# Splitting the next chunk's first two x on ScalarE and VectorE instead of GpSimd

## The diff under test

The splits of the next chunk's batches 0 and 1 (`split_x(c + 1, 0)` and `split_x(c + 1, 1)`, each a copy to fp32r and a subtraction on 128x512) leave GpSimd's program. The copy goes to ScalarE, behind the copies of s tiles 1 and 2, the subtraction to VectorE, behind the splits of s tiles 2 and 3. Batches 2 and 3, and batch 1 of chunk 0, stay on GpSimd.

```diff
@@ GpSimd, body(c, attend)
                 split_x(c, 3)
-                if c + 1 < CHUNKS:
-                    pool.wait_ge(x_loaded, 16 * NT * (c + 2))
-                    split_x(c + 1, 0)
-                    split_x(c + 1, 1)
                 if attend:
@@ ScalarE
+            def x_copy(c, b):
+
+                act.wait_ge(x_loaded, 16 * NT * (c + 1))
+                act.wait_ge(left_ready, LEFT_JOBS * (c - 1) + 2 * (b + 3))
+                act.activation(xh[:, b, :, :], xraw[:, :, b * D:(b + 1) * D], ACT.Copy).then_inc(x_hi, 1)
@@ ScalarE, body(c, attend), in the loop over the s tiles t
                     if attend and t == 2:
                         for i in range(ET):
                             u_copy(c - 1, i)
+                    if c + 1 < CHUNKS and t in (1, 2):
+                        x_copy(c + 1, t - 1)
@@ VectorE
+            def x_split(c, b):
+                dve.wait_ge(x_hi, CB * c + b + 1)
+                dve.tensor_tensor(xl[:, b, :, :], xraw[:, :, b * D:(b + 1) * D],
+                                  xh[:, b, :, :].bitcast(F32), ALU.subtract).then_inc(x_lo, 1)
@@ VectorE, body(c, attend)
                 s_add(c, 2)
                 s_split(c, 2)
+                if c + 1 < CHUNKS:
+                    x_split(c + 1, 0)
                 s_add(c, 3)
                 s_split(c, 3)
+                if c + 1 < CHUNKS:
+                    x_split(c + 1, 1)
```

## The computation

```python
x = _layernorm(x + _L0_gnn_ref(x, adj, alpha, w, d, fc_w, fc_b), axis=-1)
x = _layernorm(x + _L1_gnn_ref(x, W_lin, W_val, a, W_out, adj, src, dst), axis=-1)

def _L0_gnn_ref(x, adj_mx, alpha_train, w, d, fc_in_w, fc_in_b):
    x0 = x
    h = jnp.einsum('bnd,ed->bne', x, fc_in_w) + fc_in_b
    alph = jax.nn.sigmoid(alpha_train)[:, None]
    w_eff = w * jnp.clip(d, 0.0, 1.0) @ w.T
    for _ in range(8):                                  # dt = 1/8
        ax = jnp.einsum('nm,bmd->bnd', adj_mx, h)
        f = alph * 0.5 * (ax - h) + h @ w_eff - h + x0
        h = h + dt * f
    return h

def _L1_gnn_ref(H, W_lin, W_val, a, W_out, A0, src, dst):
    Xq = (H @ W_lin.T).reshape(bt, n, h, dh)
    Xv = (H @ W_val.T).reshape(bt, n, h, dh)
    e = jnp.einsum('behd,hd->beh', leaky_relu(Xq[:, src] + Xq[:, dst], 0.2), a)
    e = e + jnp.log(A0[src, dst] + 1e-8)[None, :, None]
    attn = softmax of e over the edges of one src
    Y = segment_sum(attn[..., None] * Xv[:, dst], src)
    return Y @ W_out.T
```

## Baseline

| | before |
|---|---|
| median of 3 runs | 410.22 us (409.78 to 412.11) |
| the profiled execution | 411.28 us, span 409.5 us |
| TensorE matmul busy | 384.6 us, 94% |
| VectorE busy | 256.7 us, 63% |
| ScalarE busy | 146.5 us, 36% |
| GpSimd busy | 116.2 us, 28% |
| granted TensorE clock | 0.991 |
| chain that ended last, by engine | PE 74%, DVE 17%, ACT 4% |

### Profiler output for the unedited kernel

The page is one execution under the profiler, slowest core; times in us unless marked ns, Lnnn a source line. Parts: engine busy times, 40 slices in busy tenths (PEclk is TensorE's granted clock), DMA queues, the critical chain, the costliest instruction groups (busy, mean ns, idle before and its releaser), DMA issues.

```text
span 409.5 us, 5446 instructions
## 1 busy us (share of the span) xinstructions
PE 384.6 (94%) x1970; PEld 329.2 (80%) x1970; DVE 256.7 (63%) x731; ACT 146.5 (36%) x317; POOL 116.2 (28%) x138
## 2 busy tenths in 40 slices
PE   4999999999999999899999998999999999998990
PEld 3778899898888998888889978887899798875670
DVE  6878756354584435964665449645665386578866
ACT  3321412321125234222153562130617622345453
POOL 2601040120024500322658203126564001273114
PEclk9999999999999999999999999999999999999996
DMA  8200000300002300601443106114431220141015
GB/s 220 43 2 0 2 0 0 106 0 2 0 0 104 103 2 2 205 0 51 78 128 105 51 27 177 55 53 77 117 116 51 59 96 2 51 77 27 2 51 154
DMA packets 26943, 24.54 MB, mean 60 GB/s; under 512 B 2978, under 2 KB 20260, under 8 KB 26916
## 3 DMA queue, kind: packets, MB, share of 16 engines
q1 hardware_dynamic: 23348, 17.90, 14.2%
q0 software_dynamic: 2752, 6.29, 7.3%
q10 hardware_dynamic: 816, 0.00, 0.1%
HBM read 15.28 MB, written 8.91 MB: 59 GB/s over the span
## 4 chain that ended last, share of the span: by engine, by line
PE 74%; DVE 17%; ACT 4%; DMA 1%; POOL 1%; issue 1%; SPq 1%; DVEq 0%
PE yps L717 20%; PE left L785 20%; PE left L807 16%; PE att L717 7%; PE yps L750 5%; DVE tv L1259 3%; PE att L773 2%; DVE smg L1350 1%; DMA r<-in_adj_dram 1%; DVE tv L1253 1%; DVE gl L1242 1%; DVE y L1234 1%; PE att L814 1%; DVE sme L1352 1%; ACT r L546 1%
## 5 line engine op out<-in xcount | busy, mean ns | idle before, releaser
L717 PE MATMUL yps<-rh,kth 128*128 128x384 f32 x192 | 65.3, 340 | 2.5 <-DVE y L1227 2.5
L717 PE MATMUL yps<-rh,ktl 128*128 128x384 f32 x192 | 64.3, 335 | 0.0
L717 PE MATMUL yps<-rl,kth 128*128 128x384 f32 x192 | 64.3, 335 | 0.0
L1217 DVE TENSOR_TENSOR ktl<-left,kth 128x512 fp32r<-128x512 f32 x32 | 22.0, 688 | 38.1 <-ACT kth L538 38.1
L1225 DVE TENSOR_TENSOR y2l<-yps,y2h 128x256 fp32r<-128x256 f32 x32 | 13.5, 422 | 49.0 <-ACT y L562 48.8
L561 ACT ACTIVATE y2h<-yps 128x256 fp32r<-128x256 f32 x32 | 12.3, 386 | 78.3 <-PE yps L717 78.3
L717 PEld LDWEIGHTS yps<-rh,kth 128*128 128x128 f32 x192 | 36.1, 188 | 3.6 <-DVE y L1227 3.1
L717 PEld LDWEIGHTS yps<-rl,kth 128*128 128x128 f32 x192 | 36.1, 188 | 0.3
L397 POOL CAST xh<-xraw 128x512 fp32r<-128x512 f32 x15 | 10.0, 669 | 92.4 <-DMA xraw<-in_x_dram 75.2
L717 PEld LDWEIGHTS yps<-rh,ktl 128*128 128x128 f32 x192 | 36.0, 188 | 0.0
L538 ACT ACTIVATE kth<-left 128x512 fp32r<-128x512 f32 x32 | 19.0, 594 | 36.3 <-PE left L785 36.3
(11 more groups left out here) (302 smaller groups left out, 917.5 us busy)
## 6 DMA issues: line engine op xcount, KB each, us to landing
xraw<-in_x_dram SPq DMA_DIRECT2D x16, 256.0 KB, 4.1
x_rows<-y SPq DMA_DIRECT2D x12, 256.0 KB, 2.2
r<-x_rows SPq DMA_DIRECT2D x3, 1024.0 KB, 5.5
out_dram<-r SPq DMA_DIRECT2D x12, 256.0 KB, 2.3
u_rows_d<-tv SPq DMA_DIRECT2D x6, 256.0 KB, 2.1
r<-in_adj_dram SPq DMA_DIRECT2D x4, 256.0 KB, 3.8
out_dram<-xraw SPq DMA_DIRECT2D x4, 256.0 KB, 2.6
r<-u_rows_d,small POOLq DMA_INDIRECT x12, 5.3
```

What stands on the lines that cost most here:

```text
L717: mm = pe.matmul(out_ap, l, r, start=(i == 0), stop=(i == len(todo) - 1))
L1217: dve.tensor_tensor(ktl[:, b % 2, j, :], left[(j - 1) % 2][:, :], kth[:, b % 2, j, :].bitcast(F32), ALU.subtract).then_inc(left_free, 1)
```

## Expected

TensorE, busy for 94% of the span, was taken to set the kernel's end. 410.22 less 2.46 us of waits plus 0.1 us for added work gave 407.9, with faster matmuls 407.8 us, between 406.8 and 409.3.

## Timing with the edit

Change in run time: -0.29%.

| | before | after |
|---|---|---|
| median, 20 runs each | 409.79 us (408.80 to 412.11) | 408.63 us (408.25 to 410.47) |
| ratio | | 0.9971, 95% interval 0.9959 to 0.9984 |
| the profiled execution | 411.28 us, span 409.5 us | 410.41 us, span 408.4 us |
| VectorE, ScalarE, GpSimd busy | 256.7, 146.5, 116.2 us | 257.0, 149.4, 104.7 us |

The change makes the kernel 0.29% faster, 1.2 us: clear of the noise, and about half of what was forecast. A second comparison of the two kernels gave 0.9961 (0.9938 to 0.9983), with medians of 408.38 and 410.37 us, 2.0 us apart. The median of the kernel before came out as 409.79, 410.59 and 410.37 us in three sets of executions, so the gain is known only as 1.2 to 2.0 us.

The account below looks back on a forecast made before the run.

Parts of the forecast that it names:

- faster by over 0.5%: Whole kernel: faster by over 0.5% had chance 0.64, within 0.5% 0.32.
- The cause of the gain: Softmax of chunks 1 and 2: GpSimd's splits of x delay VectorE by 1.53 us, and TensorE awaits the split of y.
- both waits of TensorE: Chunks 1 and 2: TensorE's waits for the split of y, 1.25 and 1.21 us, should vanish, 2.46 us in all.
- what a wait costs: The matmul after such a wait runs 0.45 us and not 0.33; a little more may return: 407.8, not 407.9 us.
- the added work: Two VectorE subtractions per chunk, about 0.69 us each, fit its idle time; 0.1 us allowed at chunk 0's end.
- The other side: Three chunk boundaries: subtractions cost TensorE 0.7 us each, softmax slow from its own operands, 412.3 us; slower by over 0.5%: 0.04.

## Afterwards

### Why the prediction was right in direction and too large in size

Forecast were 407.8 us from 410.22, a gain of 2.4 us; measured were 408.63 us against 409.79 us beside it, a gain of 1.2 us. A second comparison gave 0.39%, about 1.6 us, with the medians 2.0 us apart, so the forecast gain was too large by 0.4 to 1.2 us. The time lay in the range given, but faster by over 0.5% was held likeliest, and the gain was 0.29%.

**The cause of the gain was named rightly.** The prediction said that GpSimd's splits of the next x slowed VectorE's softmax, and that TensorE waited for the split of y queued behind it. With GpSimd silent there the three products behind the reciprocal take 0.42 us each, where they took up to 0.87, 1.51 and 0.72 us, and that wait is gone. (The prediction left out the third product, 0.29 us; that changes nothing, as the delay was larger than the wait without it.) Putting GpSimd's copies and subtractions back at the old place, while x stayed split by ScalarE and VectorE, took the kernel to 410.89 us, 1.0001 of before. Moving the splits behind the softmax on GpSimd alone, with no work for the other engines, gave 407.98 us, 0.9936 of before (0.9911 to 0.9960). So the main cause of the measured gain is that two engines no longer meet beside the softmax, not the choice of engines for the splits.

The Trainium skill, in SBUF — State Buffer, section Who interferes with whom, says that a VectorE instruction with two SBUF inputs contends with a GpSimd instruction that reads SBUF, and that the one issued second blocks until the first is through. The traces agree: the product into sme began at 170.03 us, 0.13 us after a GpSimd subtraction of 1.35 us, and took 1.51 us where it takes 0.42 alone, while in another execution the split of y, which has one input in PSUM, took 0.41 us beside just such a subtraction. Each slowed product ended 0.27 to 0.29 us behind the end of the GpSimd instruction that it met, whether it was a copy or a subtraction.

**The step that failed: both waits of TensorE, 1.25 and 1.21 us, were taken as what every execution pays.** The prediction took their sum, 2.46 us, off the median. They came from one trace, and that execution took 411.28 us where the median was 409.79. GpSimd starts when x has landed. In that trace it started within 0.05 us of the first product in both chunks. In a second trace of the same kernel, an execution of 409.00 us, it started 0.59 us later in chunk 1, two of the three products ran in 0.42 us, and TensorE waited not at all for the split of y there and 0.83 us in chunk 2. Counted from the end of the first baby product, the two executions of before stand 2.6 and 0.8 us above the changed kernel's 392.7 us. The measured 1.2 us, and the 1.6 to 2.0 us of the second comparison, lie between. In the trace of a kernel with GpSimd's start held until the end of the reciprocal the waits were 0.81 us twice: how much a meeting costs depends on which of its operations meets which product. That this explains the whole spread of the kernel before (409.0 to 413.3 us over 29 executions) is not shown. The kernel with the held start spread too, from 408.82 to 412.30 us; the hold only bars an earlier start, and x landing after the reciprocal, by 0.62 us in the second trace of the kernel before, still sets a later one. And the first baby product, ahead of all this, took 2.96 to 4.75 us in eight traces, which adds to the spread of every kernel.

**A term too small: what a wait costs.** A little was allowed for the slower matmul behind a wait, in all 0.1 us. Measured was 0.3 us for each wait: between two traces of the kernel before, one with the wait of 1.25 us in chunk 1 and one without, TensorE's next work came 1.55 us later. About 0.13 us of it are slower matmuls behind the wait, and 0.16 us the last matmul ahead of it, which runs out with nothing beside it. This pulled the other way.

**A term too small: the added work.** In chunk 1 both subtractions fitted into VectorE's idle time, as foreseen: 2.01 and 0.45 us of it stayed. At the end of chunk 0, 0.1 us was allowed and 0.26 us paid: the second subtraction put VectorE's first out_add (the addition that ends an out product) back, so that it began 1.85 us behind the end of the turn of x, its transposition on TensorE (116.63 against 114.78 us) and not 1.33 us (114.55 against 113.22 us), and the third out product needs the bank that this addition frees. Moving the subtraction behind the bias additions gained back 0.05 us of it. This cost is the likely part of why the kernel with the splits merely moved on GpSimd has a shorter span behind the first baby product, 392.1 us against 392.6 to 392.7; beside that, eight transposes of gathered rows in chunk 3 took 1.09 us against 0.87, but they took 0.87 to 1.09 us over all eight traces, and why is open.

**The other side did not come.** The added work held no s chain up, and the softmax's own operands did not make it slow: they are the same at 0.42 and at 1.51 us.

### What to carry to other kernels

Two executions of the same program can pay differently for two engines meeting on SBUF where one of them starts when a DMA lands. Before a wait from one trace is taken as the gain, compare that execution's time with the median, and price the wait as a part of the executions only; a kernel whose times spread over 4 us, while seven of nine of another's lie within 0.7 us, hints that something meets by chance. And try first the cheaper move: the same engine, a few instructions later, where the other has slack, gave as much as handing the work to two others: 0.9936 against 0.9971 and 0.9961 of before, with intervals that overlap.

### What the runs showed of the hardware

- The first baby product of chunk 0 took 2.96, 2.97, 2.99, 3.00, 3.00, 3.43, 3.60 and 4.75 us in eight executions. In the longest its matmuls began 0.43 us apart up to 14.5 us and 0.23 us apart behind that, while the granted clock in the profile's record read 1.00 all along: this row of the changed kernel's windows (window, its length, busy us and count of TensorE, its weight loads, VectorE, ScalarE, GpSimd, then granted clock, DMA share, GB/s), with 10 matmuls in 4 us, and below it the same window of its second trace, with 20:

```profile
11.00:15.00 4.00, 4.00 (x10) 3.19 (x11) 4.00 (x7) 1.72 (x5) 3.92 (x4) 1.00 0.37 70
```

```profile
11.00:15.00 4.00, 4.00 (x20) 3.27 (x20) 4.00 (x7) 1.83 (x5) 3.92 (x4) 1.00 0.36 69
```

  The Trainium skill, in TensorE: Matmul & The Clock Gate, Part 1, gives 426.7 ns from start to start at 512 columns for 1.2 GHz and 215.7 ns for 2.4 GHz, and says that the number of matmuls at the lower rate differs by run. The 0.43 us agrees, 0.23 us lies about 7% above its figure, and the granted clock recorded here does not show it. The change does not touch this product, but it made one execution 1.8 us longer, as much as the change gives.
- A meeting can slow both engines, each waiting for the instruction that the other has begun: GpSimd's copy took 0.61 us at its quickest, up to 0.80 us beside the softmax's products, and 1.07 us beside s_split; s_split itself went from 0.69 to 1.09 us, the first of a chunk to 1.30 us, and ended 0.55 to 0.56 us behind the GpSimd subtraction that it met. The copies ended 0.46 to 0.48 us behind the VectorE instruction that they met.
